# Attention plus experts on one core: q stored once, attention rows loaded between compact rows, last folds and first scatters moved

### What is the reference?

```python
xn = layernorm(x)
# attention, 16 heads of width 8, chunk mask (chunks of 64)
q, k, v = xn @ Wq.T + bq, xn @ Wk.T + bk, xn @ Wv.T + bv
scores = where(mask, -inf, einsum(q, k) * attn_scale)
attn = softmax(scores) @ v  -> @ Wo.T + bo
# experts: 8, top 2, capacity 320 each, over all 4096 tokens
probs = softmax(xn @ Wr); scores, experts = top_k(probs, 2); scores /= scores.sum(-1)
for e in range(8):
    eligible = (experts == e).any(-1) & ~fb_mask
    rank = cumsum(eligible) - 1
    keep = eligible & (rank < 320); overflow = eligible & ~keep
    y[overflow] = y_fb                      # gelu(xn @ fw1 + fb1) @ fw2 + fb2
    fb_mask |= overflow
    y[kept tokens] += w_e * (gelu(xn[kept] @ W1[e] + b1[e]) @ W2[e] + b2[e])
out = x + attn + y
```

### What was edited?

- q's three parts are stored once, in three blocks, instead of six (three with some of them again in turned order); `load_qk` and `load_m` fetch them turned, with more and smaller transfers (8 instead of 6 for q and k of a batch, 20 instead of 16 for its compact rows).
- The attention rows of batch 0 are loaded between the compact rows of batches 2 and 3, those of batch 1 between those of batches 3 and 4; before, both came together after the compact rows of batch 3.
- The last batch's folds, row maxima and the two parts of its shift move from the end of the second block into the third, on VectorE behind the first unit of its first group; the transposition of the shift comes ahead of the third group on TensorE, the copy to shT is VectorE's and its store SyncE's.
- The scatters of the first two of 32 tiles move to the end of the first block.
- The fallback network of batch 0 leaves out its first two tiles (no token there can overflow a capacity of 320); their rows are zeroed instead.
- VectorE waits for the broadcast biases only ahead of `fallback_out(0)`, `normalise(1)` and the transposition of batch 1 come earlier, one GELU goes ahead of the routing's exponential, and ScalarE runs one small exponential at the start of the third block.

```diff
-QBLOCKS = 2 * NPARTS
-MLOADS = 16
+MLOADS = 20
+LOADS = 10
+EARLY = 2
...
+        def in_turn(a, n):
+            first = min(n, NPARTS - a)
+            return [(0, a, first)] + ([(first, 0, n - first)] if n > first else [])
...
         def load_qk(sp, nb, slot, sem):
             for a in range(NPARTS):
-                sp.dma_start(qT[rows, slot, :, :]..., qp_d[bass.ds((nb * QBLOCKS + 1 + a) * P, NPARTS * P), :]...)
+                for at, block, some in in_turn(a, NPARTS):
+                    sp.dma_start(qT[r0 + at * D:r0 + (at + some) * D, slot, :, :]...,
+                                 qp_d[bass.ds((nb * NPARTS + block) * P, some * P), :]...).then_inc(sem, 16)
...
         def load_m(sp, n):
-                for a in range(2):
-                    sp.dma_start(mq[rows, slot, :, :]..., qp_d[q0:q0 + 2 * P, :]...).then_inc(b_ld[slot], 16)
-                    sp.dma_start(mk[rows, slot, :, :]..., kp_d[k0:k0 + 2 * P, :]...).then_inc(b_ld[slot], 16)
+                load(mq, qp_d, r0, 0, 2)
+                load(mk, kp_d, r0, 0, 2)
+                load(mq, qp_d, r0 + 2 * D, 1, 1)
+                load(mq, qp_d, r0 + 3 * D, 0, 1)
+                load(mk, kp_d, r0 + 2 * D, 0, 2)
...
                 def store_parts(n):
-                    for d, blocks, m, first, part, some in ((qp_d, QBLOCKS, 0, 0, 1, 1), (qp_d, QBLOCKS, 0, 1, 0, NPARTS),
-                                                            (kp_d, NPARTS, 1, 0, 0, NPARTS), (qp_d, QBLOCKS, 0, 4, 0, 2)):
+                    for m, d in ((0, qp_d), (1, kp_d)):
...
+                pool.wait_ge(s_xgz, 32)
+                pool.wait_ge(s_ix, 1)
+                for t in range(EARLY):
+                    scatter(pool, t)
...
+            def first_tile(f):
+                return CAP // P if f == 0 else 0
...
-                dve.wait_ge(s_bcr, 16 * 4)
                 split(0, ...)
...
-                split(3, (nothing, nothing, nothing, shift_logits), lambda: fallback_out(0))
+                split(3, (nothing, nothing, nothing, shift_logits), nothing)
+                dve.wait_ge(s_bcr, 16 * 4)
+                fallback_out(0)
...
+                sp.wait_ge(s_clq, 4)
+                sp.wait_ge(s_xgz, 32)
                 for p in (2, 3):
                     next_m(p)
                     sp.wait_ge(s_y, B // 2 - 1 + p)
                     sp.dma_start(xT2[:, p % 2, :], ...).then_inc(s_xl[p % 2], 16)
-                sp.wait_ge(s_clq, 4)
-                sp.wait_ge(s_xgz, 32)
-                for k in range(2):
-                    load_qk(sp, k, k, a_ld[k])
+                    load_qk(sp, p % 2, p % 2, a_ld[p % 2])
                 next_m(4)
                 next_m(5)
...
-                for j in range(-1, 4):
-                    finish(B - 1, j)
+                finish(dve, B - 1, -1)
...
-                shift_rows(B - 1)
...
-                transpose_shifts(B - 1)
...
+                sp.wait_ge(b_tc, B)
+                sp.dma_start(sh_d[B - 1], shT[:, (B - 1) % 2, :]).then_inc(b_st[(B - 1) % 2], 16)
...
+                act.activation(warm[:, :], scale_s[:, :], ACT.Exp)
...
+                def last_shift_row():
+                    k = (B - 1) % 2
+                    dve.wait_ge(b_t, B)
+                    dve.wait_ge(b_st[k], 16 * ((B - 1) // 2))
+                    dve.tensor_copy(shT[:, k, :], p_shift).then_inc(b_tc, 1)
...
+                last = [[lambda j=j: finish(dve, B - 1, j) for j in range(4)], [], [last_shift_row], []]
                 for k, g in PRE:
-                    group(0, k, g, behind=g)
+                    group(0, k, g, behind=g, between=last[g])
...
                 for k, g in PRE:
+                    if g == 2:
+                        transpose_shifts(pe, B - 1)
+                    if g == 3:
+                        pe.wait_ge(b_tc, B)
                     group(0, k, g, behind=g)
```

More of the change, by code:

```diff
@@ L92, in moe_attention_kernel @@
         keep_min = sb("keep_min", [P, P])
+        ident_bf = sb("ident_bf", [P, P], BF16)
         BC = [("b2", E * P), ("fb2", P), ("bv", P), ("bo", P)]
@@ L111, in moe_attention_kernel @@
         xT2 = sb("xT2", [P, 2, T])
+        NS = H * 10 // 8
+        NY = 14
+        NX = NS - NY
+        HY = NY // 2
+        RS = 3
+        NCP = 3
+        TS = 17
+        EX0 = (0, 10)
+        FB1, FB2 = (1, 3, 5, 7), (9, 10, 11, 12, 13, 14, 15, 16)
+        SCRATCH = (("half", 2 * HY * 8 * P // 4), ("quarter", HY * 8 * P // 8), ("eighth", HY * 8 * P // 16),
+                   ("blkmax", 2 * NS * 8), ("negm", H * TPB), ("shift", H * TPB), ("shT", P))
+        scratch = sb("scratch", [P, sum(n for _, n in SCRATCH)])
+        part_of, w0 = {}, 0
+        for name, n in SCRATCH:
+            part_of[name] = scratch[:, w0:w0 + n]
+            w0 += n
+        xnT = scratch[:, 0:TOK]
+        half = part_of["half"].bitcast(BF16).rearrange("p (h y b c) -> p h y b c", h=2, y=HY, b=8)
+        quarter = part_of["quarter"].bitcast(BF16).rearrange("p (y b c) -> p y b c", y=HY, b=8)
+        eighth = part_of["eighth"].bitcast(BF16).rearrange("p (y b c) -> p y b c", y=HY, b=8)
+        blkmax = part_of["blkmax"].rearrange("p (k s) -> p k s", k=2)
+        negm = part_of["negm"].rearrange("p (h t) -> p h t", h=H)
+        shift = part_of["shift"].bitcast(BF16).rearrange("p (a h t) -> p a h t", a=2, h=H)
+        shT = part_of["shT"].bitcast(BF16).rearrange("p (k t) -> p k t", k=2)
         c12 = ctx.enter_context(ExitStack())
@@ L224, in bc8, with scatter @@
             return a.unsqueeze(2).to_broadcast([P, NT, E])
+        def scatter(pool, t):
+            for a in range(TOPK):
+                pool.indirect_dma_start(
+                    out=xg_d[:, :], out_offset=bass.IndirectOffsetOnAxis(ap=idx[:, a, t:t + 1], axis=0),
+                    in_=xn_all[:, t, :], in_offset=None,
+                    bounds_check=SLOTS - 1, oob_is_err=False).then_inc(s_sc, 16)
+        def in_turn(a, n):
+            first = min(n, NPARTS - a)
+            return [(0, a, first)] + ([(first, 0, n - first)] if n > first else [])
         def load_qk(sp, nb, slot, sem):
             for a in range(NPARTS):
[L229 to L233, removed]
+                r0 = PROWS * a
+                for at, block, some in in_turn(a, NPARTS):
+                    sp.dma_start(qT[r0 + at * D:r0 + (at + some) * D, slot, :, :].rearrange("r h t -> r (h t)"),
+                                 qp_d[bass.ds((nb * NPARTS + block) * P, some * P), :].rearrange("(r h) t -> r (h t)", h=H)).then_inc(sem, 16)
+                sp.dma_start(kT[r0:r0 + PROWS, slot, :, :].rearrange("r h t -> r (h t)"),
                              kp_d[bass.ds(nb * NPARTS * P, NPARTS * P), :].rearrange("(r h) t -> r (h t)", h=H)).then_inc(sem, 16)
@@ L239, in load_m, with load @@
                 heads = slice(G * hq, G * (hq + 1))
-                for a in range(2):
[L241 to L248, removed]
+                def load(tile, d, r0, block, some):
+                    d0 = (n * NPARTS + block) * P
+                    sp.dma_start(tile[r0:r0 + some * D, n % 2, :, :].rearrange("r g t -> r (g t)"),
+                                 d[d0:d0 + some * P, :].rearrange("(r h) t -> r h t", h=H)[:, heads, :]
+                                 .rearrange("r g t -> r (g t)")).then_inc(b_ld[n % 2], 16)
+                r0 = 32 * hq
+                load(mq, qp_d, r0, 0, 2)
[3 more added lines that the diff above has]
+                load(mk, kp_d, r0 + 2 * D, 0, 2)
         def load_shifts(sp, n, k):
@@ L309, in store_parts @@
                     sp.wait_ge(s_p1, 2 * n + 2)
-                    for d, blocks, m, first, part, some in ((qp_d, QBLOCKS, 0, 0, 1, 1), (qp_d, QBLOCKS, 0, 1, 0, NPARTS),
-                                                            (kp_d, NPARTS, 1, 0, 0, NPARTS), (qp_d, QBLOCKS, 0, 4, 0, 2)):
-                        sp.dma_start(d[(n * blocks + first) * P:(n * blocks + first + some) * P, :].rearrange("(j p) t -> p j t", p=P),
-                                     parts[:, n % 2, m, part:part + some, :]).then_inc(s_st[n % 2], 16)
+                    for m, d in ((0, qp_d), (1, kp_d)):
+                        sp.dma_start(d[n * NPARTS * P:(n + 1) * NPARTS * P, :].rearrange("(j p) t -> p j t", p=P),
+                                     parts[:, n % 2, m, :, :]).then_inc(s_st[n % 2], 16)
                 for n in range(2):
@@ L322, in _ @@
                     if n in (3, 4):
-                        sp.wait_ge(s_st[n - 3], 64)
+                        sp.wait_ge(s_st[n - 3], 32)
                         load_m(sp, n - 3)
@@ L329, in _ @@
                 for k in range(2):
-                    sp.wait_ge(s_st[k], 64 * (B // 2))
+                    sp.wait_ge(s_st[k], 32 * (B // 2))
                 sp.wait_ge(s_xgz, 32)
@@ L342, in _ @@
                 pool.memset(zeros, 0.0).then_inc(s_zero, 1)
+                pool.memset(yfb_all[:, 0:CAP // P, :], 0.0).then_inc(s_const, 1)
                 ch.inc(pool.memset(keep_min[:, :], HUGE))
```

(143 more changed lines are left out.)

59 lines of the change are left out of this document (3 added, 56 removed).

### What does the profiler show before the change?

One profiled execution on the slowest core, in us unless ns is written; L12 is line 12 of the kernel. 1 busy time (PEld: TensorE's weight loads), 2 busy tenths in 40 slices (PEclk: granted clock), 3 DMA queues, 4 the chain that ended last, 5 costly groups with the idle time before them and its releaser, 6 DMA issues. The chain is left out here.

```text
span 499.1 us, 10164 instructions
## 1 busy us (share of the span) xinstructions
PE 425.9 (85%) x3350; PEld 223.4 (45%) x3350; DVE 354.9 (71%) x772; ACT 340.2 (68%) x406; POOL 246.3 (49%) x252
## 2 busy tenths in 40 slices
PE   2989598879797916799999939999999999999994
PEld 1566545344352503455565523444443434444442
DVE  5674875578797943978888845778777777677775
ACT  2465543767686723488887828887878887888780
POOL 6477000677777788800000037716547465665671
PEclk9989798988897965899999968999999999999998
DMA  6868467432488792225342001372747474756001
GB/s 189 307 217 263 113 201 246 122 96 77 73 164 146 148 154 51 70 77 148 114 113 78 16 22 37 78 165 46 170 107 153 100 153 95 147 111 128 24 2 42
DMA packets 45615, 59.41 MB, mean 119 GB/s; under 512 B 9530, under 2 KB 37644, under 8 KB 44412
## 3 DMA queue, kind: packets, MB, share of 16 engines
q1 hardware_dynamic: 40332, 56.08, 46.1%
q0 software_dynamic: 4096, 2.62, 2.6%
q10 hardware_dynamic: 1152, 0.26, 0.3%
HBM read 44.00 MB, written 20.71 MB: 130 GB/s over the span
## 5 line engine op out<-in xcount | busy, mean ns | idle before, releaser
L1425 ACT ACTIVATE pb<-ps 128x1024 f32<-128x1024 f32 x160 | 155.4, 1024 | 30.3 <-PE ps L1547 30.3
L1460 DVE TENSOR_TENSOR pb<-pb,keep_min 128x512 f32<-128x512 f32 (+1 forms) x160 | 105.3, 669 | 58.9 <-ACT pb L1425 58.4
L1091 ACT ACTIVATE cp<-pm 128x1024 bf16<-128x1024 f32 x112 | 110.9, 1022 | 45.1 <-PE pm L1153 39.6
L1547 PE MATMUL ps<-qT,kT 74*128 74x384 bf16 (+3 forms) x512 | 96.0, 308 | 3.7 <-ACTq L1415 2.1
L924 POOL DMA_INDIRECT xg_d<-xn_all,idx x64 | 65.8, 1028 | 60.4 <-issue 60.4
L958 DVE TENSOR_REDUCE blkmax<-pm 128x8 f32<-128x1024 f32 x48 | 58.7, 1222 | 44.9 <-PE pm L1153 44.6
L1565 PE MATMUL po<-pb,v_s 128*32 128x512 f32 (+3 forms) x1024 | 89.3, 445 | 0.7 <-DVE pb L1460 0.7
L1391 POOL DMA_INDIRECT g<-y_d,idx_s x64 | 70.5, 1102 | 23.9 <-issue 17.1
L1547 PEld LDWEIGHTS ps<-qT,kT 74*128 74x128 bf16 x512 | 37.8, 98 | 76.7 <-ACT pb L1425 47.5
L1144 PE MATMUL pm<-mk,mq 32*128 32x128 bf16 (+3 forms) x512 | 43.5, 315 | 19.3 <-DMA mk<-kp_d 9.1
L1153 PE MATMUL pm<-hide,ident_bf 128*128 128x256 bf16 (+1 forms) x320 | 48.5, 265 | 0.0
(11 more groups left out here) (142 smaller groups left out, 570.3 us busy)
## 6 DMA issues: line engine op xcount, KB each, us to landing
qT<-qp_d SPq DMA_DIRECT2D x24, 384.0 KB
kT<-kp_d SPq DMA_DIRECT2D x24, 384.0 KB
mq<-qp_d SPq DMA_DIRECT2D x64, 64.0 KB, 3.1
mk<-kp_d SPq DMA_DIRECT2D x64, 64.0 KB, 3.2
w_s<-in_L_ffn_W_dram SPq DMA_DIRECT2D x16, 256.0 KB, 3.2
qp_d<-parts SPq DMA_DIRECT2D x8, 384.0 KB, 2.8
kp_d<-parts SPq DMA_DIRECT2D x8, 384.0 KB, 3.4
xT<-xnT_d SPq DMA_DIRECT2D x12, 256.0 KB, 4.7
```

The source lines that it names most:

```text
L1091: act.activation(cp[:, y % NCP, :, :], pm[:, bank:bank + 2, :].rearrange("p a (b c) -> p (a b) c", c=P), ACT.Copy).then_inc(b_cp, 1)
L1425: act.activation(pb[:, r, :], ps[:, s:s + 2, :].rearrange("p a c -> p (a c)"), ACT.Exp).then_inc(a_e, 1)
L1460: dve.tensor_tensor(v, v, m, ALU.min).then_inc(a_m, 1)
L1547: mm = pe.matmul(o, kT[0:SROWS, k % 2, h, kt * P:(kt + 1) * P], qT[0:SROWS, k % 2, h, 0:nq], start=(c0 % 512 == 0), stop=True, skip_group_ ...
```

### How long did it take before?

| what | value |
|---|---|
| median of 3 runs | 504.94 us |
| profiled execution: its own time | 500.97 us |
| its span in the trace | 499.1 us |
| PE busy, 0 to 30, 30 to 70, 70 to 105 us | 18.54, 33.12, 30.37 us |
| PE busy, 160 to 180, 180 to 220 us | 13.80 of 20, 26.76 of 40 us |
| granted TensorE clock, 160 to 180, 180 to 220 us | 0.93, 0.73 of full |
| PE busy, 275 to 300 us | 16.64 of 25 us |
| PE busy, 340 to 400, 400 to 460 us | 58.59, 59.95 of 60 us |
| second layer of the fallback network in the first block, L687 | 20.7 us busy, 128 matmuls |
| GpSimd's scatters, L924 | 64, mean 1028 ns |
| HBM read, written | 44.00, 20.71 MB |

### Did it help?

The kernel now needs 5.9% more time.

The changed kernel took 534.12 us in the median of 4 runs (529.03 to 542.98), the kernel before 504.78 us (499.28 to 512.89): a ratio of 1.0586, 95% interval 1.0443 to 1.0729. It is slower by about 29 us.

The account below looks back on a forecast made before the run. The prediction took TensorE as busy throughout the third block, leaving only waits ahead of it to gain. Gains of 2 to 3, 3 and 6 us summed to about 11 to 12 us, giving 493 us, range 485 to 501.

Parts of the forecast that it names:

- The step that failed: Third block: TensorE is busy 59.95 us of 60, so the change can only gain in the waits ahead of it.
- The wait for compact rows at batch 4: Start of batch 4, TensorE: loading one batch earlier removes this 9.1 us wait, about 14 us of waits stay; gain 2 to 3 us.
- The passage to the third block: Last halving to first scores: scores start 5 us earlier, folds delaying masks give about 2 us back; net 3 us.
- The first block, 6 us: First block: the 4.7 us bias wait and half a fallback batch (2.6 and some 2 us) go, partly hidden; 6 us.
- The early scatters: End of the first block: four scatters of 1.27 us each may hold it for 1 us or so.
- The way to the other side: Scatters cost 5 us, folds delay masks 4 us, issues cost 2 us, first block gains little: 508 us; slower given 0.05.

### Why was the prediction wrong?

The forecast was 493 us, about 12 us faster; it became 29 us slower. The step that failed stands in its first sentence: since TensorE is busy from end to end in the third block, the change could only gain in the waits ahead of it. That holds as long as the loads behind TensorE keep their length, and the sum had no term for it. A batch occupies TensorE for about 24 us. Its loads took about 17 us from the issue of the last one, but were first issued some 3 us into the batch before and landed only 0.6 to 4.4 us ahead of the scores that need them, 2 us ahead in most batches; TensorE already waited 0.7 us for them once. So next to no reserve was there. The change cut two of a batch's six transfers in two: q's second and third group of 24 rows came in pieces of 16 and 8 neighbouring rows. That made the loads 22 to 28 us long, TensorE waited 23.0 us for them (11.2 us at once in one place; 15.4 us in a shorter execution with the same pieces alone), and its granted clock, which stood at full speed in the middle of the third block before, fell to 1.2 GHz in the longest wait (0.94 of full on the mean there).

**The main cause of the outcome is that these pieces are narrow: they alone are worth some 32 us, 533.11 us with them against 501.15 us without.** With q alone put back (stored and loaded as before), the kernel took 501.15 us. With the pieces of 16 and 8 rows cut from q's old six blocks it took 533.11 us. So neither the single copy in HBM nor its place is needed. As many transfers, each over all 24 rows and half of the heads, took 499.95 us. So it is not their number. Two pieces of 12 neighbouring rows took 520.22 us. The same two pieces with every second row took 496.53 us. So it is not the number of rows in a transfer either, but the stretch of neighbours that it covers. In numbers: 12 rows of 16,384 bytes that finish together in 1.28 us make 154 GB/s when they are spread over 24 partitions; in a piece of 12 neighbours most rows take 1.9 to 2.0 us, which is about 100 GB/s. The Trainium skill has a rule for it on the page "SBUF — State Buffer", section "Door 1: The DMA port swizzle": four neighbouring partitions share a port, and the rate of a transfer goes by the ports it reaches, about 27.2 GB/s each. By that page an estimate is 6 ports and 163 GB/s for 24 rows, 3 ports and 82 GB/s for 12 neighbours; the trace agrees with the first and lies somewhat above the second. What no run here separates is the side on which the stretch counts, since rows that are neighbours in the partitions are neighbours in HBM too. Nor do the profiles place all of the 32 us: the third block is 22 us longer with the pieces of 16 and 8 rows and just as much with those of 12 rows, though the medians of the two kernels differ by 13 us; the rest of the difference lies in the blocks ahead, and its cause stays open.

The other steps:

- *The wait for compact rows at batch 4 (9.1 us) goes, the wait for the experts' rows stays, in all 2 to 3 us.* In the changed kernel both are there, 8.7 and 10.9 us, because the slowed attention rows stand in the same queue. (The narrower pieces of compact rows are not needed for it: with whole compact rows and cut attention rows the longest such wait was 8.7 us as well.) With q put back the first is gone and the second is 9.4 us, so the two went from 14.8 to 9.4 us. In the two other kernels whose attention rows are not slowed, the second is 10.3 and 9.9 us. The gain is 4.5 to 5.4 us, more than forecast; the forecast's own working, 14 us left of 14.8 (it wrote 15 to 16), gave less than 1 us and not the 2 to 3 it put down. The mechanism held.
- *The passage to the third block, 5 us earlier and 2 us given back.* It became 3.7 us shorter (6.5 to 2.8 us), and 3.6 us shorter in the three kernels whose loads are not slowed, whose third blocks took 205.7, 207.9 and 208.0 us instead of 204.3 us. That gives back 1.4 to 3.7 us and leaves a net of 0 to 2 us against the 3 us forecast. The mechanism held, the term was too large; what part of the longer block the moved folds cost, no run separates.
- *The first block, 6 us.* Of 9.3 us (the wait of 4.7 us for the broadcast biases, 2.6 and 2 us for half a fallback batch) the forecast let 6 stand as partly hidden. This term did not appear. The block took 88.8 us before; in the changed kernel 93.5 us, in five other kernels that share its code 87.8 to 94.8 us. The wait for the biases is gone, but with q put back ScalarE waits 6.0 us for a store of q's parts (3.8 us before). The early scatters, priced at 1 us or so and left out of the sum, then hold the block open: in all six kernels that have them the next block starts 1.9 us behind the last scatter. With q put back VectorE is done at 84.4 us, the scatters at 85.9 us, and the next block starts at 87.78 us. Before, it started 0.5 us behind VectorE. Measured against that, the scatters cost 0.6 to 3.8 us in the six profiles.
- *All that is left when the attention rows are not slowed:* with q put back 0.9894 of the time before (0.9823 to 0.9966), some 5 us; with every second row, which keeps the rest of the change too, 0.9804 (0.974 to 0.9868), some 10 us. The sum said 11 to 12 us, so without the failed step the forecast would have been high by a few us, out of terms that were partly too small and partly too large.
- *The way to the other side* was seen in scatters, folds and issues, at 508 us. That the transfers themselves could become slower was not among them, although the change's text says that q is loaded in other pieces.

### What carries over to other kernels?

A transfer that is hidden behind an engine has a reserve, and it is read from when the data lands and when it is needed, not from the two lengths: here 17 us against 24 us looked like 7 us and was mostly 2. A change of the transfer's shape has to be priced against that reserve even if the bytes stay the same. When a load has to be cut, try it along the free dimension or by every second row, so that each piece still covers all partitions: here the same two pieces cost nothing as every second row and 19 us as neighbours. A rate in GB/s that fell while the DMA engines' busy share rose pointed here at the form of the transfers, not at their amount.

### What did the runs show of the hardware?

- With 24 rows to a transfer, the 144 rows of 16 KB of a batch run in 12 lanes (12 rows in flight at once for most of the loads), each row at about 1.28 us. The Trainium skill, page "DMA: Bandwidth & Descriptors", section "Why a DMA increments its semaphore by 16 and not by 1", has a transfer run on the largest number of engines up to 16 that divides its rows, which is 12 for 24; the lanes agree.
- With pieces of 8 and 16 rows, 8 and 16 rows were in flight at once for about 16 us each of the changed kernel's third block, and 16 lanes were no faster for it: over its middle the DMA engines' busy share rose from 0.59 to 0.71 and the rate fell from 122 to 103 GB/s.
- One wait of 11.2 us on TensorE brought its granted clock from full to half (0.95 over the 10 us in which it began, 0.50 over the next 10 us, 0.87 over the 10 us behind).
- A block that ends with scatters on GpSimd was followed by the next one 1.9 us behind the last scatter, in all six profiles that have them.
- The first block, with the same code, took from 87.8 to 94.8 us in five profiles, so a gain of a few us there can't be read from one profile.
